# Count matrix: ScalarE makes the narrow one-hots of each first tile, and stores the edge sums

### Which function is being tuned?

```python
s = jax.ops.segment_sum(x[src], dst, num_segments=N_NODES)                       # layers 0, 3
deg = jax.ops.segment_sum(jnp.ones((src.shape[0], 1), x.dtype), dst, num_segments=N_NODES)
...
act_e = jnp.concatenate([h[dst], h[src], e], axis=1) @ Wm.T + bm                 # layer 2
a = jax.ops.segment_sum(act_e, dst, num_segments=n_nodes) / denom
```

### What was edited?

ScalarE writes the narrow one-hot of a visit's first tile in two activations, |low - x| (the low parts of the first tile are stored negated for that) and then max(0, 1 - that), into a ring of eight buffers up to eight visits ahead of TensorE; the second activation waits for the first. It does so for window w + 1 before it evacuates window w. VectorE keeps the narrow one-hot of the second tile and both wide ones. TensorE waits for ScalarE's count (`los`) at each visit. ScalarE also issues the stores of the edge sums, which GpSimd did.

```diff
--- before.py
+++ after.py
@@ -154,7 +154,7 @@
                         out = d["dsts"][:].rearrange("p (q h) i -> p q h i", h=2)[:, :, j // 2, j % 2]
                     else:
                         out = to[j % 2][:].rearrange("p (q h) -> p q h", h=2)[:, :, j // 2]
-                    nc.vector.tensor_copy(out, cols_ps[:, n, j * NQ:(j + 1) * NQ])
+                    nc.vector.tensor_scalar(out, cols_ps[:, n, j * NQ:(j + 1) * NQ], -1.0 if n == 2 and j % 2 == 0 else 1.0, None, ALU.mult)
...
@@ -261,15 +261,18 @@
         nodes = m.sb("nodes", [P, NPAD])
         low = m.sb("low", [P, P], I16)
         shifts = m.sb("shifts", [P, NWIN])
-        hot_lo = m.sb("hot_lo", [P, GT, P], BF16)
+        lows_made = m.sb("lows_made", [P, SRING, P], BF16)
+        apart = m.sb("apart", [P, SRING, P], BF16)
+        one = m.sb("one", [P, 1])
+        hot_lo = m.sb("hot_lo", [P, P], BF16)
         hot_hd = m.sb("hot_hd", [P, GT, KB * WIN], BF16)
         hot_d = m.sb("hot_d", [P, GT, WIN])
         ring = m.sb("ring", [P, SRING, GT, D])
         seg = m.sb("seg", [WIN, 2, D])
         cnt_ps = [m.ps(f"cnt_ps{i}", [P, 2, 512]) for i in range(2)]
         seg_ps = [m.ps(f"seg_ps{i}", [WIN, 512]) for i in range(2)]
-        consts, dots, attrs, past, past_act, past_pe, summed, emptied = (
-            m.sem(n) for n in ("consts", "dots", "attrs", "past", "past_act", "past_pe", "summed", "emptied"))
+        consts, dots, attrs, past, past_act, past_pe, summed, emptied, los, away = (
+            m.sem(n) for n in ("consts", "dots", "attrs", "past", "past_act", "past_pe", "summed", "emptied", "los", "away"))
         hots, counted, stored = ([m.sem(f"{n}{j}") for j in range(2)] for n in ("hots", "counted", "stored"))
         arrived = [m.sem(f"arrived{i}") for i in range(2)]
         lows, places, dsts = (d[n] for n in ("lows", "places", "dsts"))
@@ -284,14 +287,7 @@
                            allow_small_or_imprecise_dtypes=True).then_inc(consts, 1)
             nc.gpsimd.iota(nodes[:], [[1, NPAD]], base=0, channel_multiplier=0,
                            allow_small_or_imprecise_dtypes=True).then_inc(consts, 1)
-            with pool.Fori(0, NWIN, 2) as w0:
-                for u in range(2):
-                    w = bounded(nc, pool.snap(w0 + u), NWIN - 1)
-                    pool.wait_ge(emptied, w + 3)
-                    waited(pool, past)
-                    pool.dma_start(d["se"][bass.ds(w * WIN, WIN), :], seg[:, u, :]).then_inc(stored[u], 16)
-            for u in range(2):
-                pool.wait_ge(stored[u], 16 * NWIN // 2)
+            nc.gpsimd.memset(one[:], 1.0).then_inc(consts, 1)
 
         @block.sync
         def _(sp):
@@ -338,7 +334,8 @@
                     at, now = bass.ds(g, 1), n.value
                     for j in range(GT):
                         dve.wait_ge(counted[j], now)
-                        nc.vector.tensor_scalar(hot_lo[:, j, :], low[:], lows[j][:, at], None, ALU.is_equal)
+                        if j == 1:
+                            nc.vector.tensor_scalar(hot_lo[:], low[:], lows[j][:, at], None, ALU.is_equal)
                         nc.vector.tensor_scalar(hot_hd[:, j, :], codes[:], shifts[:, bass.ds(w, 1)],
                                                 places[j][:, at], ALU.add, ALU.is_equal).then_inc(hots[j], 1)
                     dve.wait_ge(summed, now + SRING - 1)
@@ -360,10 +357,13 @@
             def visit(u, opens):
                 now = n.value
                 slot = bounded(nc, pe.snap(now % SRING), SRING - 1)
+                pe.wait_ge(los, now)
+                waited(pe, past_pe)
                 for j in range(GT):
                     first = opens and j == 0
-                    left = hot_lo[:, j, :]
+                    left = hot_lo[:] if j else lows_made[:, bass.ds(slot, 1), :].rearrange("p a l -> p (a l)")
                     pe.wait_ge(hots[j], now)
+                    waited(pe, past_pe)
                     nc.tensor.matmul(cnt_ps[u][:, 0, :], left, hot_hd[:, j, 0:512], start=first, stop=True, skip_group_check=True)
                     nc.tensor.matmul(cnt_ps[u][:, 1, 0:KB * WIN - 512], left, hot_hd[:, j, 512:], start=first, stop=True, skip_group_check=True).then_inc(counted[j], 1)
                 pe.wait_ge(dots, now)
@@ -385,11 +385,34 @@
 
         @block.scalar
         def _(act):
-            visits, more = Held(m, act, "visits", MOST + SRING, SRING), Held(m, act, "more", NG, 1)
-
-            def evacuate(w, u):
-
-                act.wait_ge(summed, visits.value)
+            lo, end = Held(m, act, "lo", NG - 1), Held(m, act, "end", NG)
+            n, last = Held(m, act, "n", MOST, 1), Held(m, act, "last", MOST + SRING, SRING)
+
+            def low_bits(entry):
+
+                lo.set(entry & 255)
+                end.set(entry >> 8)
+                with act.Fori(lo.value, end.value) as g:
+                    now = n.value
+                    slot = bounded(nc, act.snap(now % SRING), SRING - 1)
+                    act.wait_ge(summed, now)
+                    waited(act, past_act)
+                    nc.scalar.activation(apart[:, bass.ds(slot, 1), :].rearrange("p a l -> p (a l)"), low[:], ACT.Abs, bias=lows[0][:, bass.ds(g, 1)]).then_inc(away, 1)
+                    act.wait_ge(away, now)
+                    waited(act, past_act)
+                    nc.scalar.activation(lows_made[:, bass.ds(slot, 1), :].rearrange("p a l -> p (a l)"), apart[:, bass.ds(slot, 1), :].rearrange("p a l -> p (a l)"),
+                                         ACT.Relu, bias=one[:, 0:1], scale=-1.0).then_inc(los, 1)
+                    n.add(1)
+
+            def store(w, u):
+
+                act.wait_ge(emptied, w + 3)
+                waited(act, past_act)
+                act.dma_start(d["se"][bass.ds(w * WIN, WIN), :], seg[:, u, :]).then_inc(stored[u], 16)
+
+            def evacuate(w, u, visits):
+
+                act.wait_ge(summed, visits)
                 waited(act, past_act)
                 act.wait_ge(stored[u], 16 * (w >> 1))
                 waited(act, past_act)
@@ -398,12 +421,25 @@
                                      ACT.Copy, accum_out=d["bound"][:, bass.ds(w, 1)])
                 nc.scalar.copy(seg[:, u, :], seg_ps[u][:, 0:D]).then_inc(emptied, 1)
 
-            with act.Fori(0, NWIN, 2) as w0:
-                entries = window_entries(nc, act, d["wins"], bounded(nc, act.snap(w0), NWIN - 2), 2)
+            act.wait_ge(consts, 5)
+            low_bits(window_entries(nc, act, d["wins"], 0, 1)[0])
+            with act.Fori(0, NWIN - 2, 2) as w0:
+                entries = window_entries(nc, act, d["wins"], bounded(nc, act.snap(w0 + 1), NWIN - 2), 2)
                 for u, entry in enumerate(entries):
-                    more.greatest((entry >> 8) - (entry & 255), 1)
-                    visits.add(more.value)
-                    evacuate(bounded(nc, act.snap(w0 + u), NWIN - 1), u)
+                    last.set(n.value + (SRING - 1))
+                    low_bits(entry)
+                    w = bounded(nc, act.snap(w0 + u), NWIN - 1)
+                    evacuate(w, u, last.value)
+                    store(w, u)
+            last.set(n.value + (SRING - 1))
+            low_bits(window_entries(nc, act, d["wins"], NWIN - 1, 1)[0])
+            evacuate(NWIN - 2, 0, last.value)
+            store(NWIN - 2, 0)
+            last.set(n.value + (SRING - 1))
+            evacuate(NWIN - 1, 1, last.value)
+            store(NWIN - 1, 1)
+            for u in range(2):
+                act.wait_ge(stored[u], 16 * NWIN // 2)
```

More of the change, by code:

```diff
@@ L469, in phase_rest @@
         codes = m.sb("codes", [P, KB * WIN], I16)
-        low = m.sb("low", [P, P], I16)
+        low = m.sb("low", [P, GT, P], I16)
         shifts = m.sb("shifts", [P, NWIN])
@@ L484, in _ @@
             nc.gpsimd.iota(codes[:], [[1, KB * WIN]], base=0, channel_multiplier=0).then_inc(consts, 1)
-            nc.gpsimd.iota(low[:], [[1, P]], base=0, channel_multiplier=0).then_inc(consts, 1)
+            nc.gpsimd.iota(low[:, 0, :], [[-1, P]], base=0, channel_multiplier=0).then_inc(consts, 1)
+            nc.gpsimd.iota(low[:, 1, :], [[1, P]], base=0, channel_multiplier=0).then_inc(consts, 1)
             nc.gpsimd.iota(shifts[:], [[KB * WIN, NWIN]], base=0, channel_multiplier=0,
@@ L491, in _ @@
         def _(dve):
-            dve.wait_ge(consts, 4)
+            dve.wait_ge(consts, 5)
             n = Held(m, dve, "n", MOST, 1)
@@ L499, in body @@
                         dve.wait_ge(counted, n.value)
-                        nc.vector.tensor_scalar(hot_lo[:], low[:], d["lows"][j][:, at], None, ALU.is_equal)
+                        nc.vector.tensor_scalar(hot_lo[:], low[:, j, :], d["lows"][j][:, at], None, ALU.is_equal)
                         nc.vector.tensor_scalar(hot_hd[:], codes[:], shifts[:, bass.ds(w, 1)], d["places"][j][:, at],
@@ L513, in _ @@
         def _(pe):
-            pe.wait_ge(consts, 4)
+            pe.wait_ge(consts, 5)
             pe.sem_inc(counted, 1)
```

### What does the profiler show before the change?

One profiled execution on the slowest core, in us unless ns is written; L12 is line 12 of the kernel. 1 busy time (PEld: TensorE's weight loads), 2 busy tenths in 40 slices (PEclk: granted clock), 3 DMA queues, 4 the chain that ended last, 5 costly groups with the idle time before them and its releaser, 6 DMA issues. The chain is left out here.

```text
span 2729.6 us, 39552 instructions
## 1 busy us (share of the span) xinstructions
PE 2064.4 (76%) x8265; PEld 822.4 (30%) x8266; DVE 1737.0 (64%) x3458; ACT 810.8 (30%) x1578; POOL 843.0 (31%) x944
## 2 busy tenths in 40 slices
PE   4988887737888967666666666666643998998998
PEld 1333333313444631111111111111102554554454
DVE  4877777645985548988988988988871332342112
ACT  0122334430010125545545545545530111221000
POOL 1001111110000004777777777777772000000000
PEclk9999999978998975555555555555556999998999
DMA  1222222213122210011011011111012213221110
GB/s 42 81 77 77 75 75 73 75 50 121 46 79 62 65 35 9 16 19 20 16 20 19 16 20 20 16 20 20 16 23 76 62 61 95 66 67 60 43 44 23
DMA packets 204778, 129.52 MB, mean 47 GB/s; under 512 B 34200, under 2 KB 203898, under 8 KB 204744
## 3 DMA queue, kind: packets, MB, share of 16 engines
q1 hardware_dynamic: 176008, 114.32, 14.1%
q0 software_dynamic: 28736, 14.77, 3.5%
HBM read 95.68 MB, written 33.32 MB: 47 GB/s over the span
## 5 line engine op out<-in xcount | busy, mean ns | idle before, releaser
L1358 POOL DMA_INDIRECT g_parts<-heads,at_rowno x800 | 769.3, 962 | 298.3 <-issue 255.2
L813 PE MATMUL g_agg<-g_AT,g_parts 128*128 (+1 forms) x3150 | 625.8, 359 | 48.7 <-PEq L878 37.3
L1402 PE MATMUL at_s_ps<-at_none,at_identb 128*128 128x448 bf16 x700 | 387.8, 554 | 324.0 <-ACT g_parts L1426 160.2
L813 PEld LDWEIGHTS g_agg<-g_AT,g_parts 128*128 128x128 bf16 x3150 | 310.8, 99 | 353.2 <-PEq L878 39.2
L1403 PE MATMUL at_s_ps<-at_ajp,at_pick 12*128 12x448 bf16 x700 | 383.8, 548 | 0.0
L367 PE MATMUL bd_cnt_ps<-bd_hot_hd,bd_hot_lo 128*128 128x512 bf16 x586 | 226.0, 390 | 96.8 <-DVE bd_hot_hd L342 79.4
L342 DVE TENSOR_SCALAR bd_hot_hd<-bd_codes,bd_shifts,gi_places 128x800 bf16<-128x800 int16 x586 | 282.5, 482 | 0.0
L1402 PEld LDWEIGHTS at_s_ps<-at_none,at_identb 128*128 128x128 bf16 x700 | 76.2, 109 | 591.3 <-ACT g_parts L1426 241.4
L341 DVE TENSOR_SCALAR bd_hot_lo<-bd_low,gi_lows 128x128 bf16<-128x128 int16 x586 | 147.7, 252 | 142.3 <-issue 104.9
L1426 ACT COPY at_S<-at_s_ps 128x448 f32<-128x448 f32 x350 | 168.1, 543 | 142.7 <-DVE at_idx L1519 94.2
L292 POOL DMA_DIRECT2D se<-bd_seg x98 | 56.1, 572 | 480.3 <-ACT bd_seg L399 480.3
(11 more groups left out here) (290 smaller groups left out, 1925.6 us busy)
## 6 DMA issues: line engine op xcount, KB each, us to landing
bd_ring<-in_edge_attr SPq DMA_DIRECT2D x293, 128.0 KB, 2.1
g_parts<-heads,at_rowno POOLq DMA_INDIRECT x800, 2.4
g_parts<-ptab SPq DMA_DIRECT2D x12, 672.0 KB, 5.8
ptab<-g_stage SPq DMA_DIRECT2D x14, 336.0 KB, 2.9
c_inv<-inv SPq DMA_DIRECT2D x14, 224.0 KB, 2.5
c_xT<-xT SPq DMA_DIRECT2D x14, 224.0 KB, 2.7
g_inv<-inv SPq DMA_DIRECT2D x14, 224.0 KB, 2.8
g_meT<-meT SPq DMA_DIRECT2D x14, 224.0 KB, 2.5
```

The lines of the kernel that those rows point to most:

```text
L813: ins = nc.tensor.matmul(out, d["parts"][:, k, part, :], d["AT"][:, k, bass.ds(c * CH, CH)], start=(k == 0 and part == 0), stop=(k == KB - ...
L1358: nc.gpsimd.indirect_dma_start(G[:, k, :], None, heads, bass.IndirectOffsetOnAxis(ap=rowno[:, k:k + 1], axis=0)).then_inc(q[f"gath{half}"] ...
L1402: nc.tensor.matmul(s_ps[n % 4][:, 0:CH], identb[:], none[:, cols], start=True, stop=False)
```

### How fast was the old version?

| | before |
|---|---|
| time, median of 3 (us) | 2729.82 |
| lowest, highest (us) | 2728.06, 2732.50 |
| profiled execution: time, span (us) | 2731.55, 2729.6 |
| TensorE busy, whole span | 2064.4 us, 76% |
| VectorE busy | 1737.0 us, 64% |
| ScalarE busy | 810.8 us, 30% |
| 300 to 500 us of the span: matmul busy | 159.2 us |
| the same stretch: VectorE busy, ScalarE busy | 143.8 us, 77.9 us |

### Did it help?

The kernel now needs 4.6% more time.

| | before | after |
|---|---|---|
| time, median (us) | 2731.16 | 2857.82 |
| lowest to highest, 4 runs each (us) | 2728.06 to 2732.86 | 2852.56 to 2863.26 |
| profiled execution: time, span (us) | 2731.55, 2729.6 | 2852.56, 2851.0 |
| ratio after / before, 95% interval | | 1.0465 [1.0441, 1.0489] |
| start of the first to start of the last wide one-hot of the stage (us) | 529.8 (42.5 to 572.3) | 657.8 (42.1 to 699.9) |

The change costs 127 us. In the profiled executions the count-matrix stage got 128.0 us longer, and what follows its last wide one-hot got 9.5 us shorter; 2.9 us of the difference in span (121.4 us) lie elsewhere.

The account below looks back on a forecast made before the run. ScalarE was to become the bound in windows of two or three visits: from 2,730 us, 22 us more, under 10 us saved by VectorE in long first windows, perhaps 5 us for TensorE's waits, giving 2748 us, range 2698 to 2800.

Parts of the forecast that it names:

- ScalarE becomes the bound in short windows: Count-matrix stage, windows of two or three visits: ScalarE over by about 12 us in 200, 22 us more over 370 us.
- A store costs ScalarE 0.39 us of issue: ScalarE's edge-sum stores: forty-six in the 200 us stretch, at 0.39 us of issue each, add 18 us.
- some 5 us for waiting: ScalarE, ahead of its stores: waiting until each edge sum is copied, some 5 us in the 200 us stretch.
- Reading the window table costs 1.54 us per pair: ScalarE, between pieces of work: VectorE's 1.54 us per pair, 23 times in the 200 us stretch, 35 us.
- 1.0 to 1.1 us for a visit's activations: ScalarE per visit: two activations at 0.35 us, 0.3 us for signal and loop; 107 to 118 us in 200 us.
- ScalarE has 158 us to give: ScalarE in the 200 us stretch: 127 us of waiting, plus 31 us if table loads go away, 158 us.
- The table loads go away: ScalarE's loop: table loads, placed there because nothing loaded a table before it, might vanish, freeing 31 us in 200 us.
- TensorE's extra waits add perhaps 5 us: TensorE in each visit: the added waits, mostly hidden behind its matmuls, add perhaps 5 us.
- VectorE's saving of 0.1 us per visit, 29 us: VectorE, one narrow one-hot fewer per visit: at most 0.17 us freed, 0.1 us after TensorE's signal, 29 us over 293 visits.
- the other side, 2701 us: If ScalarE's activations and loop cost 0.8 us per visit, it fits under VectorE's new pace; all 29 us show, 2701 us.

### Why was the prediction right in direction and wrong in size?

The forecast was 17 us slower (2748 us); measured were 127 us. The main cause is that ScalarE's program for a window became longer than everybody else's. With one of its two activations a visit left out, the kernel took 2775.7 us instead of 2857.8 us, 82 us less, and leaving out both brought no more (2776.9 us). Its wait for TensorE at an evacuation had fallen from 127 us in a stretch of 200 us (the wait ahead of its table loads among it) to 0.8 us. The second cause is the 45 us that stay when ScalarE is fast again: they agree with what TensorE's added wait and increments cost when they were put alone into the kernel before (54 us).

- **ScalarE becomes the bound in short windows**: right. But the prediction summed 165 to 176 us of its work for 107 visits, against 158 us to be had: 12 us over in 200 us. In the trace 85 visits filled the 200 us, so 107 visits take 252 us: 52 us over. This is the sum that failed. By the rows, scaled to 107 visits and their 44 windows, the 252 us are about 65 us of stores, 13 us for reading the window table, 56 us of evacuations and 118 us of activations with their loop.
- **A store costs ScalarE 0.39 us of issue** (18 us in the stretch): the term most in error. Taken from the row of a transfer's issue, it left out what the sequencer does around it. With the stores given back to GpSimd the kernel took 2799.9 us, 58 us less; per store, 1.47 us of ScalarE's program went. Over 46 windows that is 68 us, against 18 us and some 5 us for waiting in the forecast. The Trainium skill, in DMA: Bandwidth & Descriptors (Issuing engines are not separate DMA queues), says that the sequencer's time to initiate a DMA is usually small beside the DMA itself. The store's row agrees, 0.33 us beside a median of 1.4 us from issue to landing. But the row is not what the store costs the engine that issues it, if that engine is the bound.
- **Reading the window table costs 1.54 us per pair** (35 us in the stretch): too much. Without stores the gap at a pair's start is 0.61 us, 14 us for 23 pairs. VectorE's 1.54 us, from which it was taken, contain more than ScalarE's program shows for it. That hid some 20 us of the error in the stores.
- **1.0 to 1.1 us for a visit's activations**: nearly right. The loop over the windows is written out twice, once for each window of a pair; a visit took 1.14 us in one copy and 1.30 us in the other, from one visit's first activation to the next visit's. Each activation takes 401 ns, not 350: the estimate came from an activation without a pointer bias (309 ns) and one of a single column (294 ns). The Trainium skill, in ScalarE: Activation LUTs (What ACT_TABLE_LOAD costs), gives about 280 ns and 0.833 ns per column for an activation with a pointer bias. At 128 columns that is an estimate of 387 ns; the trace, with 401 ns, nearly agrees.
- **ScalarE has 158 us to give** (127 us of waits and 31 us of table loads): it had 153 us. One of the waits in the list, 4.9 us long, lies before the stretch; ScalarE was busy 77.9 us in it, 30.8 us of that in table loads. An evacuation itself didn't get longer, 1.07 us from its start to the end of the copy in both kernels, but 0.20 us of idle time now stands ahead of it.
- **The table loads go away**: the loop's 49 fell to 21, but all of these came in the first window, 20 of them between its visits, where 2.40 us per visit set the pace. With the table loaded ahead the kernel took 2831.0 us, 27 us less; 15 us of the stage's gain lay in the first window. The forecast had no such term.
- **TensorE's extra waits add perhaps 5 us**: with a wait and three increments a visit alone on the kernel before it took 2785.1 us, 54 us more, by 0.18 us a visit. They were not hidden behind matmuls: TensorE's visit had no slack. In the whole change they are hidden in the short windows, but behind ScalarE: without the three increments it took 2854.9 us, no measurable difference, and the last 166 visits took 406 us in both. They return as soon as ScalarE is faster: with one activation or none it is 2776 us, 45 us above the kernel before.
- **VectorE's saving of 0.1 us per visit, 29 us**: with the one-hot left out and made by nobody, 2724.0 us, 7 us less. The expected price in waits for TensorE was far too small. So the other side, 2701 us, was out of reach however fast ScalarE was: without its activations the kernel took 2776.9 us.

The right direction owes something to luck. Had ScalarE kept up, the prediction would have had the kernel 29 us faster; it would have been 45 us slower, by a term that was put at 5 us.

Taken away alone, the parts sum to more than 127 us (82 for the second activation, 58 for the stores, 27 for the loads), because the second activation and the stores are two ways out of the same excess. By place in the stage they do add up. Of the 128 us that it grew in the profiled executions, 51 us are what TensorE's added instructions cost alone there, 14 us more lie in the first window with its table loads, and 61 us more in the last 166 visits, where taking away the second activation or the stores brings the same 345 us, give or take 2; 2 us are left.

### What carries over to other kernels?

Before work moves to an idle engine, sum that engine's whole program between two events it must answer, loop instructions, waits and the surroundings of each transfer's issue included, and not the busy time of its rows. Ask what is left on the engine that is to be relieved if the work simply vanished: one run of that showed 7 us, which no helper could beat. Where an engine already runs neck and neck with the bound, each wait and increment that the handover adds to it can show in the time, as the 54 us did here; and the sign of the new bound was that its wait for the others went to nearly zero.

### What did the runs show of the hardware?

A semaphore increment after each of two waits, per visit of TensorE, cost 17 us over 293 visits (0.06 us a visit), and a further wait on the same signal as the next one, with its increment, 37 us (0.13 us). Neither is a busy instruction in the profile; the time ahead of the next weight load shows as "issue".

A store issued by ScalarE shows 0.33 us in its row and held up ScalarE's next activation by 1.4 to 1.6 us, which the profile put down to TensorE. The copy's end to the next activation was 1.27 us: 0.22 us until the issue, 0.33 us of issue, 0.72 us behind it. In that last part stand the register instructions for the next activation (a row of 119 ns at 333.0 us). With the store away the same row stood at 344.2 us, ahead of the copy at 344.42 us, so it was done while the evacuation ran. The store has to wait for the copy, and what follows it in the program waits with it; that this is the whole of the cost beyond the row is not shown.

A visit took 1.14 us in one copy of ScalarE's loop and 1.30 us in the other, with 0.18 and 0.28 us between its two activations, for the same instructions. With one activation added ahead of the loop, or with the stores on GpSimd, it was 0.18 to 0.19 us in both copies. Why is left open.
